# Ten DMA transfers of a lap issued behind the threshold rows of the second half

### What is the reference?

```python
xn = _layernorm(x)
q, k, v = (heads(xn @ W + b) for W, b in ...)
scores = einsum('bhqd,bhkd->bhqk', q / |q|, k / |k|) / temp
vals, idx = jax.lax.top_k(scores, S // 4)
w = softmax(vals)
attn = zeros.at[rows, idx].set(w)
out = einsum('bhqk,bhkd->bhqd', attn, v) @ Wo + bo
gate = sigmoid(xn @ Wg + bg)
x = x + gate * out + (1 - gate) * xn + einsum('bsi,oi->bso', xn, sign(Wf))
```

### What does the change do?

On SyncE the block that issues the ten transfers to memory, with its waits on `s_vparts`, `s_base` and `s_gexp`, moves from ahead of `rows(i, 3)` to behind the load of `x_in`. The store of the attention and the load of `x_in` thus also stand ahead of it. All else is the same.

```diff
                                 sp.dma_start(dst[r0:r0 + DH, ...], parts[:, part, c0:c0 + S]).then_inc(s_stack.sem, 16)
+                rows(i, 3)
+                if on("back", i):
+                    wait(sp, s_attn, i, 1)
+                    sp.dma_start(attn_dram[i - 5], attn[...]).then_inc(s_attn_saved.sem, 16)
+                if on("ln", i) and (not static(i) or i > FIRST):
+                    if on("front", i):
+                        wait(sp, s_base, i, 1)
+                    sp.dma_start(x_in[:, :, :], x_v[i + 3]).then_inc(s_x.sem, 16)
+                if on("front", prev(i)):
                     rv = ring(sp, i, 1, RING_V)
                     for p in range(PARTS):
                         for c in range(2):
                             sp.dma_start(parts_dram[i + 1][...], parts[:, p, c * S:(c + 1) * S]).then_inc(s_saved.sem, 16)
                     wait(sp, s_vparts, i, 0)
                     sp.dma_start(value_dram[i + 1], v_parts[...]).then_inc(s_saved.sem, 16)
                     wait(sp, s_base, i, 0)
                     wait(sp, s_gexp, i, 0)
                     for kept, ring_buf in ((base_dram, base_r), (gate_dram, gate_r), (xn_dram, xn_r)):
                         sp.dma_start(kept[i + 1], ring_buf[...]).then_inc(s_saved.sem, 16)
-                rows(i, 3)
-                if on("back", i):
-                    wait(sp, s_attn, i, 1)
-                    sp.dma_start(attn_dram[i - 5], attn[...]).then_inc(s_attn_saved.sem, 16)
-                if on("ln", i) and (not static(i) or i > FIRST):
-                    if on("front", i):
-                        wait(sp, s_base, i, 1)
-                    sp.dma_start(x_in[:, :, :], x_v[i + 3]).then_inc(s_x.sem, 16)
                 rows(i, 7)
```

More of the change, by code:

```diff
@@ L520, in body @@
                                              parts[:, part, c0:c0 + S]).then_inc(s_stack.sem, 16)
+                rows(i, 3)
+                if on("back", i):
+                    wait(sp, s_attn, i, 1)
+                    sp.dma_start(attn_dram[i - 5], attn[:, :, :].rearrange("p t d -> p (t d)")).then_inc(s_attn_saved.sem, 16)
+                if on("ln", i) and (not static(i) or i > FIRST):
[3 more added lines that the diff above has]
+                if on("front", prev(i)):
                     rv = ring(sp, i, 1, RING_V)
@@ L531, in body @@
                         sp.dma_start(kept[i + 1], ring_buf[:, bass.ds(rv, 1), :, :].rearrange("p r t d -> p (r t d)")).then_inc(s_saved.sem, 16)
-                rows(i, 3)
-                if on("back", i):
-                    wait(sp, s_attn, i, 1)
-                    sp.dma_start(attn_dram[i - 5], attn[:, :, :].rearrange("p t d -> p (t d)")).then_inc(s_attn_saved.sem, 16)
-                if on("ln", i) and (not static(i) or i > FIRST):
-                    if on("front", i):
-                        wait(sp, s_base, i, 1)
-                    sp.dma_start(x_in[:, :, :], x_v[i + 3]).then_inc(s_x.sem, 16)
                 rows(i, 7)
```

### Where does the old version spend its time?

One profiled execution on the slowest core, in us unless ns is written; L12 is line 12 of the kernel. 1 busy time (PEld: TensorE's weight loads), 2 busy tenths in 40 slices (PEclk: granted clock), 3 DMA queues, 4 the chain that ended last, 5 costly groups with the idle time before them and its releaser, 6 DMA issues. The chain is left out here.

```text
span 2223.6 us, 71946 instructions
## 1 busy us (share of the span) xinstructions
PE 1637.8 (74%) x21931; PEld 1280.6 (58%) x21932; DVE 1683.0 (76%) x3821; ACT 1523.6 (69%) x2190; POOL 1523.4 (69%) x4121
## 2 busy tenths in 40 slices
PE   2356788888888888888888888888888787651111
PEld 1235666666666666666666666666667676540010
DVE  5222689888888888888888888888888898873333
ACT  2245688888888888888888888888888786551000
POOL 5465688887878888788787888888888787830000
PEclk9855999989989999999999998999989998755555
DMA  1433332222222222222222333233332300000000
GB/s 33 70 50 48 50 50 48 47 47 47 48 47 48 47 47 48 47 47 48 46 48 46 48 48 48 48 48 48 48 48 48 48 12 8 7 9 24 19 18 22
DMA packets 160423, 92.09 MB, mean 41 GB/s; under 512 B 11744, under 2 KB 160288, under 8 KB 160288
## 3 DMA queue, kind: packets, MB, share of 16 engines
q1 hardware_dynamic: 159200, 90.04, 24.7%
q10 hardware_dynamic: 1088, 0.52, 0.1%
HBM read 8.20 MB, written 40.63 MB: 22 GB/s over the span
## 5 line engine op out<-in xcount | busy, mean ns | idle before, releaser
L616 PE MATMUL slot<-q_stack,k_stack 128*128 (+1 forms) x5120 | 845.0, 302 | 268.0 <-DVE mask_d L1167 123.0
L831 ACT ACTIVATE mask_a<-slot 128x1024 bf16<-128x1024 f32 x768 | 763.3, 1024 | 217.7 <-PE slot L616 209.1
L616 PEld LDWEIGHTS slot<-q_stack,k_stack 128*128 (+1 forms) x5120 | 500.3, 104 | 497.7 <-issue 257.8
L1125 DVE MAX8 top<-p_sel 128x8 f32<-128x256 f32 x1024 | 387.4, 419 | 53.0 <-issue 49.3
L1167 DVE TENSOR_SCALAR mask_d<-slot 128x1024 bf16<-128x1024 f32 x256 | 310.7, 1214 | 152.2 <-PE slot L616 150.5
L647 PE MATMUL p_sel<-k_stack,q_stack 128*128 (+1 forms) x1024 | 276.1, 291 | 19.8 <-DVE top L1125 18.0
L650 PE MATMUL p_sel<-neg_ident,mask_d 128*128 128x128 bf16 x2048 | 279.1, 232 | 0.0
L627 PE MATMUL p_cnt<-half_bf,mask_a 128*128 128x1 bf16 x6144 | 232.6, 164 | 15.2 <-ACT mask_a L831 14.4
L627 PEld LDWEIGHTS p_cnt<-half_bf,mask_a 128*128 128x128 bf16 x6144 | 217.4, 97 | 28.6 <-ACT mask_a L831 16.5
L650 PEld LDWEIGHTS p_sel<-neg_ident,mask_d 128*128 128x128 bf16 x2048 | 211.7, 103 | 20.0
L667 PE MATMUL slot<-v_parts,p_hi 128*128 (+1 forms) x2048 | 160.0, 178 | 33.6 <-DVE p_lo L1184 16.8
(11 more groups left out here) (243 smaller groups left out, 3363.5 us busy)
## 6 DMA issues: line engine op xcount, KB each, us to landing
q_stack<-parts SPq DMA_DIRECT2D x288, 64.0 KB
k_stack<-parts SPq DMA_DIRECT2D x288, 64.0 KB
parts_scratch<-parts SPq DMA_DIRECT2D x192, 64.0 KB
value_scratch<-v_parts SPq DMA_DIRECT2D x32, 200.0 KB
q_stack<-thrT SPq DMA_DIRECT2D x320, 12.0 KB
x_in<-in_L_attn_x SPq DMA_DIRECT2D x32, 128.0 KB, 2.2
base_scratch<-base_r SPq DMA_DIRECT2D x32, 128.0 KB
gate_scratch<-gate_r SPq DMA_DIRECT2D x32, 128.0 KB
```

Of the source, the lines that this page charges most:

```text
L616: mm = pe.matmul(slot[SLOT[st]][:, hh * 512 + kt * S:hh * 512 + (kt + 1) * S], operand(k_stack, st, h, kt * P, P), operand(q_stack, st, h, ...
L831: act.activation(mask_a[j][:, :, :, :].rearrange("p a t s -> p (a t s)"), slot[SLOT[C[j]]][:, :], ACT.Sign).then_inc(s_mask[j].sem, 1)
L1125: ins = dve.max(top8[gp // 4][:, qt, hp, :], p_sel[:, qt * S:(qt + 1) * S])
```

### How fast was the old version?

| | us |
|---|---|
| median of 3 runs | 2224.46 |
| lowest, highest | 2223.6, 2227.41 |
| the profiled execution | 2225.89 |
| span of its profile | 2223.6 |
| busy: TensorE matmul | 1637.8 (74%) |
| busy: VectorE | 1683.0 (76%) |
| busy: ScalarE | 1523.6 (69%) |
| busy: GpSimd | 1523.4 (69%) |

### What was expected?

The prediction took the wait for all ten transfers before ScalarE overwrites `parts` as the new bound; 0.5 us a lap over some 28 laps makes 14 us, less a little, giving 2236 us, range 2198 to 2268.

### What happened to the run time?

The kernel now needs 1.4% more time.

| | before | after |
|---|---|---|
| median, us | 2224.03 (4 runs) | 2258.47 (4 runs) |
| lowest, highest | 2223.19, 2227.41 | 2253.23, 2337.54 |
| span of the profiled execution | 2223.6 | 2260.2 |
| mean step from one write of `parts` to the next, 8th to 31st | 56.70 | 59.08 |

The kernel became slower: 1.0144 times the time before, 95% interval 1.0113 to 1.0175. (The run of 2337.54 us counts as a slow one by its time and is not in the ratio, though its granted clock, 0.826, lies close to the 0.829 to 0.837 of the other three.)

The account below looks back on a forecast made before the run.

Parts of the forecast that it names:

- The gain of the early rows: Threshold rows on SyncE's queue: sent about 1.6 us earlier, there when TensorE reaches the step at about 964.
- The stall before the second half: Mid-lap, TensorE stands still 2.89 us until a threshold row arrives; sending rows at once was to remove this.
- The wait moves to the write of `parts`: Ten transfers complete at 976.2 to 976.9, about when ScalarE overwrites `parts`; engines arrive near 973 and wait there.
- Running slow behind the stall: After idling three to four microseconds, TensorE runs slow again behind 976.5, estimated to cost 0.5 us a lap.
- All laps lose alike, 28 of them: The loss per lap, taken over some 28 full laps, makes 14 us, less a little for the queues' run-ahead.
- The way out that the forecast named: SyncE issues faster on an empty queue, last store near 975.3: 1.2 us gained a lap, near 2190 us; faster 0.30.

### Why the forecast held in its mechanism and fell short in size

The kernel went from 2224.03 to 2258.47 us. The main cause is that the ten transfers, once behind the threshold rows, land only when ScalarE has stood 3.65 us before its next write of `parts`. The gain of the early rows is given back there in the same lap, and TensorE, which stands 4.14 us behind ScalarE, then runs longer at the lower clock, which makes a loss of it: a lap without an instruction fetch went from 56.70 to 58.16 us. In the traced execution four laps also held a standstill of TensorE of about 5 us in which the queue that brings instructions moved data (an instruction fetch, as it is called here; that the fetch makes the standstill is read from their falling together). With ScalarE waiting only for the six transfers that read `parts`, and nothing else changed, the kernel took 2193.72 us, under the kernel before; with the whole wait kept but TensorE given 3.23 us of work in the standstill, it took 2209.39 us against 2270.44 us for the same kernel without that work (both with eight other matmuls of a lap left out); 23 us of these 61 come from the ordinary laps and about 40 from eight laps with a fetch, which the filled kernel does not have.

Point by point:

- The stall before the second half goes away. It did: the scores that had waited 2.89 us for a row start at once.
- The wait moves to the write of `parts`, since the last of the ten would land 15.4 to 16.2 us after the thresholds are copied. It did: in the lap shown the write starts 15.28 us after the end of that copy, where it had been 15.76 in the lap that the forecast was built on. That lap was one of the longer ones: from the start of the copy to the write the means over the ordinary laps are 15.47 us before and 15.63 after, so that on average the early rows gained nothing here. SyncE was a little quicker than in the kernel before, 4.93 us for the six operand transfers in place of 5.34, and ScalarE went on 1.8 us after SyncE began to issue the tenth. The Trainium skill ("DMA: Bandwidth & Descriptors", Anatomy of one DMA) puts about 2 us of a transfer that GpSimd issues down to a fixed cost, most of it the confirmation that the last byte has landed; the 1.8 us of a transfer that SyncE issued agree in size, and no run here takes them apart.
- Running slow behind the stall costs 0.5 us a lap. This is the term that was mis-sized. The ordinary lap lost 1.46 us, three times as much: 1.03 right behind the stall, up to the copy of the next thresholds, 0.27 from there to the copy for the second half, and 0.16 up to the write. The forecast let the slow stretch only move by one step. It did move, but a second one came to it: the lower clock holds for about 13.9 us of a lap in place of 8, and early in the next lap a slow stretch of about 6.8 us stands in all five laps looked at, where before three of five had one, of about 3.4 us. No standstill of more than 0.43 us shows in the 7 us ahead of it, and what brings it on is open. That the clock is the reason for most of the loss is shown by the filled standstill: with ScalarE's wait still at 3.4 us the clock stayed at 1.00 throughout, and the ordinary lap fell from 57.58 to 56.60 us.
- All laps lose alike, 28 of them. The ramp does not: there the rows had held TensorE for up to 13.7 us, and by the seventh write the changed kernel was 14.8 us ahead.
- No lap was expected to behave otherwise. Four took 63 us and more, 21.3 us in all, with nine packets on the instruction queue in each and a standstill of about 5 us at the start of the lap. Without them the traced execution would have taken near 2241 us (2262.5 less 21.3). That this lies so close to the forecast of 2236 us is luck: the ramp and the end of the program gave back 18 us, which the forecast had no term for, and this made up for most of a loss per lap that it had put too low.
- The way out that the forecast named, that the last store lands early enough to end faster, did not come: it needed the last store some 14.6 us after the thresholds were copied. SyncE did issue a little faster, but ScalarE could go on only at 15.28.

What stays open is why the instruction fetches come in some laps. A second measurement of the changed kernel had eight long laps in its trace, six of them at other places, and took 2305.93 us; with 16 instructions of TensorE fewer there were eight, with 64 more every lap was long (2376.28 us), and with the standstill filled and no instruction more than the changed kernel has there were none. So neither the number of instructions nor the standstill at the write decides alone: in the kernel that waited for six transfers, where TensorE stood 1.77 us, there were four. What exactly brings them on was not tried. The run of 2337.54 us among the first four of the changed kernel may have held still more of them; it was not traced.

### What carries over to other kernels?

When a transfer is put behind another, look up who waits for it: here the forecast turned on a wait that cost nothing before, because its ten transfers were long done, and that had no row among the waits. Split a semaphore that covers transfers with different deadlines before reordering them; the split did nothing in the old order (1.0002) and turned a loss of 1.4% into a gain of 1.1% in the new one. And a standstill of TensorE can cost more than its length, by the lower clock behind it, so that useless matmuls placed in it can pay: four long ones, in place of eight others, took 61 us off the time here, while 32 short ones, which added 64 instructions to a lap, made every lap longer (2376.28 us in place of 2258.47).

### What did the runs show of the hardware?

- A standstill of TensorE can cost time through the clock even where TensorE is not the busiest engine (74% of the span, VectorE 76%): 3.23 us of useless matmuls a lap raised the granted clock from 0.92 to 1.00 and took about 1 us off an ordinary lap.
- With 64 instructions more in TensorE's lap, the queue that brings instructions moved data in every lap, and each step took 62 to 67 us in place of 58. The Trainium skill ("Runtime: NRT & Kernel Launch", Instruction fetch mechanics) says that a taken branch whose target is not held forces a fetch before execution goes on; the standstills of 5 us at the start of a lap, with the instruction queue at work in them, agree with it. But the same program had such standstills in four laps in one execution and in eight in another.
- SyncE issued the six operand transfers in 4.93 or 4.94 us in every lap looked at with the rows sent first, and in 4.92 to 5.44 us when they stood right behind the eighteen transfers of the stacks.
